# Wide attention: turned probabilities in one fp32 copy, values as the loaded operand on column halves

**Profiler page.** One profiled execution on the slowest core, in us unless ns is written; L12 is line 12 of the kernel. 1 busy time (PEld: TensorE's weight loads), 2 busy tenths in 40 slices (PEclk: granted clock), 3 DMA queues, 4 the chain that ended last, 5 costly groups with the idle time before them and its releaser, 6 DMA issues. The chain is left out here.

```text
span 1260.0 us, 24199 instructions
## 1 busy us (share of the span) xinstructions
PE 1078.8 (86%) x8434; PEld 618.6 (49%) x8434; DVE 863.3 (69%) x1612; ACT 620.0 (49%) x945; POOL 484.8 (38%) x432
## 2 busy tenths in 40 slices
PE   4779999996789996874648989999878999999995
PEld 2413333333323334362435457777755666666664
DVE  4788888837577746677646579999867455544442
ACT  4217877783145674415442468888732244422221
POOL 4179999000284000104550038885002144444432
PEclk9959999996779997886878999999979999999998
DMA  6361111100521110000000525554010244422222
GB/s 217 135 180 38 55 36 54 36 18 1 159 85 47 42 30 1 1 1 1 1 1 31 186 60 172 165 161 126 9 34 14 72 96 113 91 45 39 44 39 59
DMA packets 55871, 84.75 MB, mean 67 GB/s; under 512 B 10256, under 2 KB 37904, under 8 KB 55504
## 3 DMA queue, kind: packets, MB, share of 16 engines
q1 hardware_dynamic: 43280, 54.36, 13.7%
q0 software_dynamic: 12496, 29.10, 9.9%
HBM read 55.40 MB, written 22.71 MB: 62 GB/s over the span
## 5 line engine op out<-in xcount | busy, mean ns | idle before, releaser
L1466 DVE TENSOR_REDUCE part_max<-psum 128x1 f32<-128x512 f32 x256 | 165.2, 686 | 15.9 <-PE psum L1335 13.4
L1440 ACT ACTIVATE probs<-psum,mask_bias 128x1024 f32<-128x1024 f32 x128 | 141.4, 1113 | 47.0 <-PE psum L1344 44.7
L1335 PE MATMUL psum<-k_buf,q_buf 49*128 49x512 f16 x256 | 102.8, 419 | 21.6 <-DMA k_buf<-mask_scr 9.9
L2586 POOL DMA_INDIRECT sums_dram<-weighted_rows,rows_of x39 | 61.8, 1586 | 153.2 <-DVE weighted_rows L2797 143.1
L1101 DVE TENSOR_REDUCE neg_max<-psum 128x1 f32<-128x512 f32 x128 | 84.3, 688 | 26.3 <-PE psum L983 22.5
L1344 PE MATMUL psum<-q_buf,k_buf 50*128 50x512 f16 x256 | 97.2, 393 | 1.3 <-ACT probs L1440 1.2
L2722 ACT ACTIVATE hidden_hi<-psum 128x640 f16<-128x640 f32 x47 | 33.1, 704 | 119.5 <-PE psum L2640 119.5
L2784 DVE TENSOR_TENSOR prod<-psum,silu 128x682 f32<-128x682 f32 x47 | 40.8, 868 | 65.8 <-ACT silu L2740 65.8
L189 PE MATMUL psum<-experts,slot_x_hi 128*128 x234 | 83.1, 355 | 2.1 <-issue 1.9
L1737 ACT ACTIVATE xt_hi<-psum 128x512 f16<-128x512 f32 x128 | 70.3, 595 | 29.1 <-PE psum L1699 28.9
L1367 PE MATMUL psum<-probs,v_buf 128*32 128x256 f32 x1024 | 82.5, 395 | 1.0 <-ACT probs L1440 0.6
(11 more groups left out here) (458 smaller groups left out, 2980.6 us busy)
## 6 DMA issues: line engine op xcount, KB each, us to landing
z<-in_moe POOLq DMA_DIRECT2D x18, 512.0 KB, 4.1
z<-in_moe SPq DMA_DIRECT2D x9, 512.0 KB, 3.5
k_scr<-k_t_hi SPq DMA_DIRECT2D x16, 256.0 KB
v_buf<-values SPq DMA_DIRECT2D x16, 256.0 KB, 2.4
k_buf<-k_scr SPq DMA_DIRECT2D x32, 128.0 KB, 2.9
k_scr<-k_t_lo SPq DMA_DIRECT2D x12, 256.0 KB
k_buf<-k_scr SPq DMA_DIRECT2D x32, 96.0 KB
z<-in_moe POOLq DMA_DIRECT2D x6, 468.0 KB, 3.8
```

Source lines behind the costliest of these rows:

```text
L1335: pe.matmul(candidate_bank(h), q_buf[rows, r % bufs, t * P:(t + 1) * P], k_buf[rows, r % bufs, c * BANK:(c + 1) * BANK], start=True, stop= ...
L1440: act.activation(probs[:, u % 4, :, :], score_banks(u), ACT.Exp, bias=bias, scale=scale).then_inc(m.probs.sem, 1)
L1466: dve.tensor_reduce(part_max[:, r % 2, h, t, c:c + 1], candidate_bank(h), AX.X, ALU.max).then_inc(m.maxed.sem, 1)
```

**Old kernel.**

- median of 3 runs: 1265.03 us (1259.82 to 1267.17)
- the profiled execution's own time: 1261.74 us
- its span in the trace: 1260.0 us
- mean granted clock over the span: 0.919
- granted clock from 745 to 900 us: 1.00
- busy from 820 to 860 us (40 us): PE, DVE, ACT, POOL: 39.70, 39.39, 32.98, 33.99 us
- maximum (L1752) / exponential (L1727), mean of one: 1222 ns / 1116 ns
- high part of a half (L1737, ACT) / low part (L1745, DVE), mean of one: 595 ns / 680 ns
- reciprocal and product of a head (L1761, L1762): 172 and 423 ns, 16 times each

**Task.**

```
q = (x @ Wq).reshape(b, n, HEADS, DIM_HEAD).transpose(0, 2, 1, 3)
k = (context @ Wk).reshape(b, m, HEADS, DIM_HEAD).transpose(0, 2, 1, 3)
v = (context @ Wv).reshape(b, m, HEADS, DIM_HEAD).transpose(0, 2, 1, 3)
scores = jnp.einsum('bhnd,bhmd->bhnm', q, k) * scale
attn = jax.nn.softmax(scores, axis=-1)
out = jnp.einsum('bhnm,bhmd->bhnd', attn, v)
```

**Change tried.** Turned probabilities are copied once, in fp32: the first half by ScalarE, the second by VectorE. Values stay fp32 and are the loaded operand, 64 columns wide, on alternate column halves; eight fp32 matmuls a unit accumulate an output that lies turned, which is drawn to SBUF once a head and turned back by four matmuls with a fold matrix that adds the two halves. The sums come from the exponential. The low keys of the two banks lie on the two halves of the rows, against the high queries alone. Loads of operands are eight transfers a head in place of five.

```diff
--- before
+++ after
 class ValuesJob:
-        self.on_scalar = True
+        self.on_scalar = False
-    def high(self, act, bank, t):
-        full, high, _ = self.views(bank, t)
-        return act.activation(high, full, ACT.Copy)
     def low(self, dve, bank, t):
-        full, high, low = self.views(bank, t)
-        return dve.tensor_tensor(low, full, high, ALU.subtract)
+        return dve.tensor_copy(self.values[:, t // self.per_entry, :, t % self.per_entry, :],
+                               bank[:, 0:self.width].rearrange("p (h d) -> p h d", d=self.dh))
 class WideOperands:
+        self.q_twice = sb("q_twice_buf", [P, 2, NQ], F16)
         self.k = sb("k_buf", [P, 2, n_keys], F16)
-        self.kl = sb("kl_buf", [P, 2, n_keys], F16)
-        self.loads = 5
+        self.kl = sb("kl_buf", [P, 2, self.half], F16)
+        self.loads = 8
         for s in range(2):
+            rows = slice(s * dh, (s + 1) * dh)
+            keys = slice(s * self.half, (s + 1) * self.half)
+            sp.dma_start(self.q[rows, par, :], self.q_scr[head, s, :]).then_inc(sem, 16)
+            sp.dma_start(self.q_twice[rows, par, :], self.q_scr[head, 0, :]).then_inc(sem, 16)
+            sp.dma_start(self.k[rows, par, :], self.k_scr[head, 0, :]).then_inc(sem, 16)
+            sp.dma_start(self.kl[rows, par, :], self.k_scr[head, 1, keys]).then_inc(sem, 16)
 def wide_attention(...):
         def turn_bank(u, h):
-            return m.psum[:, 4 + (u * halves + h) % 2, :]
-        def out_bank(head):
-            return m.psum[:, 6 + head % 2, 0:QT * out_w].rearrange("p (t w) -> p t w", w=out_w)
+            return m.psum[:, 4 + h, :]
+        out_bank = m.psum[:, 6, :]
+        turned = m.psum[:, 7, 0:QT * dh]
         def scores(pe, u):
             for h in range(halves):
-                q = operands.q[0:rows, par, t * P:(t + 1) * P]
-                pe.matmul(score_bank(u, h), q, operands.k[0:rows, par, cols], start=True, stop=False)
-                ins = pe.matmul(score_bank(u, h), q, operands.kl[0:rows, par, cols],
-                                start=False, stop=True)
+                pe.matmul(score_bank(u, h), operands.q[0:rows, par, tokens], operands.k[0:rows, par, cols],
+                          start=True, stop=False)
+            for h in range(halves):
+                half = slice(h * dh, (h + 1) * dh)
+                ins = pe.matmul(score_bank(u, h), operands.q_twice[half, par, tokens],
+                                operands.kl[half, par, :], start=False, stop=True)
+                ins.then_inc(m.scores.sem, 1)
         def turn(pe, u):
-                if u * halves + h >= 2:
-                    pe.wait_ge(m.low_done.sem, m.low_done.at(u * halves + h - 1))
+            for h, copied in enumerate((m.high_done, m.low_done)):
+                if u >= 1:
+                    pe.wait_ge(copied.sem, copied.at(u))
         def weigh(pe, u):
-                pe.matmul(out, hi, flat[:, at:at + dh + 1], start=j == 0, stop=False)
-                pe.matmul(out[:, 0:dh], hi, flat[:, at + dh + 1:at + vw], start=False, stop=False)
-                ins = pe.matmul(out, lo, flat[:, at:at + dh + 1], start=False, stop=j == tiles - 1)
+            for h, copied in enumerate((m.high_done, m.low_done)):
+                pe.wait_ge(copied.sem, copied.at(u + 1))
+                for j in range(h * tiles // halves, (h + 1) * tiles // halves):
+                    at = dh * (j % 2)
+                    ins = pe.matmul(out_bank[at:at + dh, t * P:(t + 1) * P],
+                                    values[:, head // heads, head % heads, j, :], probs_t[u % 2][:, j, :],
+                                    start=j < 2, stop=j >= tiles - 2, skip_group_check=True)
+        def turn_back(pe, head):
+            pe.wait_ge(m.drawn.sem, m.drawn.at(head + 1))
+            for t in range(QT):
+                ins = pe.matmul(turned[:, t * dh:(t + 1) * dh], out_sb[:, t * P:(t + 1) * P], fold,
+                                start=True, stop=True)
+            ins.then_inc(m.turned.sem, 1)
         def exponentials(act, u):
-                           bias=neg_max[:, u % 4:u % 4 + 1]).then_inc(m.probs.sem, 1)
+                           .rearrange("p h q -> p (h q)"), ACT.Exp, bias=neg_max[:, u % 4:u % 4 + 1],
+                           accum_out=sums[:, head % 4, t:t + 1]).then_inc(m.probs.sem, 1)
-        def high_parts(act, u):
-            for h in range(halves):
-                act.activation(pt_hi[...], turn_bank(u, h)..., ACT.Copy, scale=PROBS_FACTOR)
-        def low_parts(dve, u):
-            for h in range(halves):
-                dve.scalar_tensor_tensor(pt_lo[...], turn_bank(u, h)..., PROBS_FACTOR, pt_hi[...],
-                                         ALU.mult, ALU.subtract).then_inc(m.low_done.sem, 1)
+        def copy_first(act, u):
+            act.activation(probs_t[u % 2][:, 0:4, :], turn_bank(u, 0).rearrange("p (j q) -> p j q", q=P),
+                           ACT.Copy).then_inc(m.high_done.sem, 1)
+        def draw(act, head):
+            act.wait_ge(m.weighted.sem, m.weighted.at((head + 1) * QT))
+            act.activation(out_sb, out_bank, ACT.Copy).then_inc(m.drawn.sem, 1)
+        def copy_second(dve, u):
+            dve.tensor_copy(probs_t[u % 2][:, 4:8, :], turn_bank(u, 1).rearrange("p (j q) -> p j q", q=P))\
+               .then_inc(m.low_done.sem, 1)
         def normalise(dve, head):
-            m.vchain.step(dve, dve.reciprocal(r, out[:, :, dh]))
+            dve.wait_ge(m.probs.sem, m.probs.at((head + 1) * QT))
+            m.vchain.step(dve, dve.reciprocal(r, sums[:, head % 4, :]))
+            dve.wait_ge(m.turned.sem, m.turned.at(head + 1))
             @block.tensor
+                    if k % QT == 0 and k >= QT:
+                        turn_back(pe, k // QT - 1)
             @block.scalar
+                    if k % QT == 0 and k >= QT:
+                        draw(act, k // QT - 1)
-                        high_parts(act, k + 1)
+                        copy_first(act, k + 1)
             @block.vector
-                    if k >= 0:
-                        low_parts(dve, k)
                     if k + 3 < units:
                         maximum(dve, k + 3)
+                    if 0 <= k + 1 < units:
+                        copy_second(dve, k + 1)
 def flamingo_gated_kernel(...):
-        values = sb("values2", [P, B, 8, NCTX // P, 129], F16, s_heads, "right")
+        values = sb("values2", [P, B, 8, NCTX // P, 64], F32, s_heads, "right")
-                m.pchain.step(pool, pool.memset(values[:, :, :, :, 64:65], 1.0))
-                m.pchain.step(pool, pool.memset(operands.kl[64:P, :, :], 0.0))
```

More of the change, by code:

```diff
@@ L33 @@
 MASK_FLOOR = -60000.0
-PROBS_FACTOR = 1024.0
 FP4_BLOCK = 16
@@ L582, in _ @@
         def _(pool):
-            on_pool(pool)
+            if on_pool is not None:
+                on_pool(pool)
         @block.tensor
@@ L1623, in __init__ @@
         self.m, self.q_scr, self.k_scr, self.dh = m, q_scr, k_scr, dh
+        self.half = n_keys // 2
         self.q = sb("q_buf", [P, 2, NQ], F16)
+        self.q_twice = sb("q_twice_buf", [P, 2, NQ], F16)
         self.k = sb("k_buf", [P, 2, n_keys], F16)
-        self.kl = sb("kl_buf", [P, 2, n_keys], F16)
-        self.loads = 5
+        self.kl = sb("kl_buf", [P, 2, self.half], F16)
+        self.loads = 8
     def load(self, sp, i):
@@ L1642, in ready, with wide_attention @@
         eng.wait_ge(signal.sem, signal.at(16 * self.loads * (i // 2 + 1)))
-def wide_attention(m, ident, operands, values, result, n_keys, heads, dh, probs, probs_t, preload, aside):
+def wide_attention(m, ident, fold, operands, values, result, n_keys, heads, dh, probs, probs_t, out_sb,
+                   preload, aside):
     nc = m.nc
@@ L1651, in wide_attention @@
     tiles = n_keys // P
-    out_w = dh + 1
-    vw = 2 * dh + 1
     rows = 2 * dh
-    flat = values[:, :, :, :, :].rearrange("p b h t w -> p (b h t w)")
-    pt_hi, pt_lo = (v.rearrange("p c (n q) -> p (c n) q", q=P).rearrange("p (s j) q -> p s j q", s=2)
-                    for v in probs_t)
     with ExitStack() as mem:
@@ L1663, in wide_attention @@
         neg_max = sb("neg_max", [P, 4], F32)
+        sums = sb("prob_sums", [P, 4, QT], F32)
         recip = sb("recip", [P, 2, QT], F32)
@@ L1682, in scores @@
                 pe.wait_ge(m.probs.sem, m.probs.at(u - 1))
+            tokens = slice(t * P, (t + 1) * P)
             for h in range(halves):
                 cols = slice(h * BANK, (h + 1) * BANK)
-                q = operands.q[0:rows, par, t * P:(t + 1) * P]
-                pe.matmul(score_bank(u, h), q, operands.k[0:rows, par, cols], start=True, stop=False)
-                ins = pe.matmul(score_bank(u, h), q, operands.kl[0:rows, par, cols],
-                                start=False, stop=True)
-            ins.then_inc(m.scores.sem, 1)
+                pe.matmul(score_bank(u, h), operands.q[0:rows, par, tokens], operands.k[0:rows, par, cols],
[5 more added lines that the diff above has]
```

(85 more changed lines are left out.)

**Outcome.** New time over old: 1.0324, so slower.

| | before | after |
|---|---|---|
| median | 1262.47 us (4 runs, 1259.82 to 1267.17) | 1304.02 us (4 runs, 1295.82 to 1305.70) |
| ratio | | 1.0324 (95% interval 1.0289 to 1.0359), slower |
| span of the profiled execution | 1260.0 us | 1303.9 us |
| first score matmul of the wide attention | 738.61 us | 745.93 us |
| end of the last head's product | 906.96 us | 951.38 us |

The wide attention, called the stage from here on, became 37.1 us longer. It also begins 7.3 us later in this execution. That is not the change: the code before 680 us is the same, and the kernel after was already 8.0 us behind there. Over the profiled executions of the eight kernels of this study the stage began anywhere from 735.2 to 745.9 us. The experiments are therefore compared by the stage's own length.

A forecast was written before the change was run, and what follows sets the result against it. TensorE alone was to bound the wide attention: 0.64 + 0.88 + 0.6 + 0.12 = 2.24 us against 2.56 us, 20 us over 64 units, less about 1 us tail, plus about 0.5 us projection. Predicted 1245 us, range 1232 to 1265 us.

The forecast's parts named there:

- relief on VectorE alone brings almost nothing: Wide attention: VectorE (2.47 us between maxima) and TensorE's unit are equally full, so freeing only VectorE would gain almost nothing.
- The forecast of some 1.9 us a unit for VectorE and ScalarE: Wide attention: VectorE loses about 0.64 us, ScalarE drops one copy but gains a draw; both reach some 1.9 us.
- Eight fp32 weighting matmuls: Wide attention, weighting on TensorE: pairs of 128 moving columns at 0.13 to 0.17 us, 0.5 to 0.7 us for eight.
- Turning back costs 0.12 us a matmul: Wide attention, head output turned back on TensorE: about 0.12 us a matmul, so 0.12 us a unit.
- The two low-key matmuls on row halves run together: Wide attention scores on TensorE: two matmuls on separate row halves run together, so 0.86 becomes 0.64 us.
- the transposes stay at 0.88 us: Wide attention, transposes on TensorE: unchanged by the change, 0.88 us of the unit's sum.
- The strongest way to a slower kernel: Wide attention weighting: 64-column fp32 matmuls fail to pair, or load and move in turn; unit 3.2 us, about 1306 us.
- Head changes stay hidden: Wide attention, switch between heads: the eight transfers should stay hidden, having a whole head's time.
- the tail costs about 1 us: End of the wide attention: the longer tail of the last head takes back about 1 us.
- the end of the projection gives about 0.5 us: End of the projection: one pass replaces two, gaining about 0.5 us.

**Why the prediction was wrong.**

The main cause of the outcome: TensorE was as full as VectorE before the change, and the change gave it more work, not less. Its unit (128 queries of one head) went from 2.47 to 2.91 us, and each of the 16 heads got 0.94 us of turning back. That makes 64 x 0.43 + 16 x 0.94 us; less the 16 times 0.37 us that VectorE's reciprocal and product used to hold up the stage, it is 37 us, against the 37.1 us (168.35 to 205.45 us) that the stage grew.

The forecast, without the turning back, was a unit of 2.12 us (0.64 + 0.88 + 0.6), so TensorE's unit was 0.79 us above it. About 0.27 us of that is the price of fp32 in the weighting, and 0.52 us is lost at changes of the shape of the tile, which the sum put at nothing.

The prediction's steps, one by one:

- *TensorE is what counts; relief on VectorE alone brings almost nothing.* Right. VectorE's busy time in 40 us fell from 39.39 to 25.18 us, and the stage still became longer. The forecast of some 1.9 us a unit for VectorE and ScalarE fits too, to about 0.2 us: a maximum of 1.22 and a copy of 0.68 us on the one, an exponential of 1.11, a sum read of 0.20, a copy of 0.60 and a quarter of a head's draw of 0.60 us on the other.
- *Eight fp32 weighting matmuls take 0.5 to 0.7 us a unit, so TensorE's unit falls from 2.56 to 2.24 us.* This step failed. It was worked out from a row of the narrow attention, "128x512 f32 x8", 1.0 us, read as eight matmuls in two rounds. The profile records an fp32 matmul as two instructions, so those were four matmuls in one round, and 512 columns take some 1.0 us and not 0.5. The count was there to see: the narrow attention's code issues four matmuls at that place. By the right reading a pair of 128-column matmuls streams 0.22 us and the eight 0.87 us; in the trace after they take 1.03 us from start to start, against 0.73 us for the 24 fp16 matmuls that they replaced. With the weighting in fp16, in the same shapes and order, it took 0.35 us and the stage fell by 42.9 us, from 205.5 to 162.6 us.
- *Turning back costs 0.12 us a matmul, 0.12 us a unit.* Mis-sized for the same reason: eight records were four matmuls, so it is 0.94 us a head and 0.235 us a unit. With three of the four matmuls left out the stage was 10.7 us shorter.
- *The two low-key matmuls on row halves run together, and the scores fall from 0.86 to 0.64 us; the transposes stay at 0.88 us.* This step failed too, and it weighs more. The two do run together, starting within 3 ns of each other, but the scores took 0.86 us and the transposes 1.02. The price of changing the shape of the tile was missing from the sum altogether. Around the row halves and the column halves TensorE changes four times in a unit. At each change the next work starts 0.09 to 0.10 us later than with one shape, and the first fp32 matmul behind a change takes 0.05 us more. Streaming alone would make 0.65 + 0.87 + 0.87 = 2.39 us of the unit's 2.91, so the four cost 0.52 us. Three runs size a change: the same instructions with two more changes a unit made the stage 18.9 us longer (0.148 us each); one change fewer, with the copy put ahead of the maximum so that no new wait arose, made it 10.5 us shorter (0.164 us each); and low keys back on full rows, one more matmul but two changes fewer, made it 4.0 us shorter (0.14 us each). Four changes in 64 units are thus 33 us by the trace and 35 to 42 us by the runs, nearly the whole growth of the stage. A mere change of type does not cost this: in the kernel before, fp32 transposes on the full array stood between fp16 matmuls on the full array, and the next work came 0.109 us behind the last transpose, its own pace. The Trainium skill has the rule on the page TensorEngine Tiling (Array Packing), section Tiling Modes under Key Properties: changing the tiling mode, as against changing the tile, drains TensorE. The traces here agree and give its size.
- *The strongest way to a slower kernel: the fp32 matmuls do not pair, about 1306 us.* The time came out there, but by luck and not for that reason. The transposes, alone on the full array, are 0.109 us apart for one record of 128 fp32 columns; the sixteen records of the weighting, of as many columns, come two by two every 0.109 us. They pair fully, and the price was in fp32 and in the changes.
- *Head changes stay hidden, the tail costs about 1 us, and the end of the projection gives about 0.5 us.* The first and the last held: the kernel after was 8.0 us behind at 680 us and 7.3 us at the start of the stage. From the start of the last maximum to the end of the stage it was 8.0 us and is now 10.2 us, so the tail costs 2.2 us.

Neither miss alone would have made the change a loss of this size. With changes of shape for free the stage would be, as an estimate, 64 x 2.39 + 16 x 0.94 = 168 us where the same sum for the kernel before gives 64 x 2.47 + 16 x 0.37 = 164 us. With the changes paid for and fp32 at the forecast price it would be 205.5 - 64 x 0.27 = 188 us, also an estimate, a loss of about half this size. With the changes paid for and the weighting in fp16 it was measured, at 5.8 us shorter than before.

The fp32 price in itself: in the same place and shape one pair of weighting matmuls follows another after 0.056 us in fp16 and, with two records to a matmul, after 0.22 us in fp32, about four times as long. The Trainium skill's page FP8 and Floating Point Precision, section TensorE Precision Notes, counts four passes through the array for true fp32; the traces agree.

What is not settled: how much of a change is the standstill and how much the exposed load. The starts in the trace show 0.10 us of the one and 0.05 us of the other at the change to the transposes, and no run separated them. And the 1255.18 us with fp16 weighting, 0.5% below the kernel before, is a time at lower precision, not a version of this kernel.

**What to carry to other kernels.**

Where two engines are equally full, a change pays only if both get less, so price the new work on each from the start times of matmuls, and check the count of records against the matmuls in the code: an fp32 matmul is two records here. Splitting the array into row or column halves needs more work of one shape between two changes than this kernel has: with one pair of 512 columns between them, the two changes eat what the pair gives (0.215 us saved, some 0.28 us lost). Order the work so that equal shapes stand together, and then look at which engine's queue the new order makes late: with the low keys moved behind the transposes the stage gained 1.9 us, and 10.5 us once VectorE's copy went ahead of its maximum.

**What the runs showed of the hardware that was not expected.**

- A change of tile shape on TensorE cost 0.14 to 0.17 us, as a mean over the changes that a run added or removed, at full granted clock. The standstill of 0.09 to 0.10 us is seen in each direction: full to row halves, row halves to full, full to column halves and back.
- fp32 transposes of 128 columns are one record each and 0.109 us apart; an fp32 matmul of 128 columns is two records of that length.
- A sum taken along with the exponential costs ScalarE a second instruction, which in the kernel after took 195 ns, 64 times. It lay in slack here. The row is that of 745 to 900 us, with 50 of the 64:

```profile
L1730 ACT ACTIVATION_READ_ACCUMULATOR ffn_weights<-psum,neg_max 128x1 f32 x50 | 9.7, 195 | 0.0
```
